# A decoder layer on eight cores: head stacks built through DRAM instead of by selection matmuls, three buffers of exponentials, and FFN weights issued by ScalarE

### Which function is being tuned?

```python
# x (32, 128, 256); 16 heads of 16; per sequence:
x = x + causal_attention(layernorm(x), Wq, Wk, Wv) @ Wo.T          # scale 16 ** -0.5
q = (layernorm(x) @ Wq.T + bq) * 16 ** -0.5                         # cross-attention
k = ctx @ Wk.T + bk
v = k @ Wv.T + bv                                                   # values from the keys
logits = q @ k (per head) + mask + side                             # side (32, 128, 128)
x = x + softmax(logits) @ v @ Wo.T + bo
h = quantize_rows(layernorm(x))                                     # 8-bit integers per row
c = silu(h @ ternary(w_gate).T) * (h @ ternary(w_up).T)             # inner size 1024
x = x + quantize_rows(c) @ ternary(w_down).T
```

### What was edited?

The queries and keys of sequences 2 and 3 of the self-attention, and all four queries of the cross-attention, go to their stacks through DRAM, as k2 did: SyncE stores the two parts and loads them with 8 DMAs of one unit each. Their picks and the copies of the picked banks are gone; q1 and k1 of sequences 0 and 1 keep theirs. The factor SCALE (1/4) moves from the pick matrix of the queries to the keys (the leads and rests of k1, k_full and its bias, undone in the cross values by 1/SCALE). p_full and p_lo get a third buffer. ScalarE issues the three loads of the FFN weights (1 MB each) in the midst of its list, where SyncE issued them right behind the other inputs. The lists of calls of TensorE, ScalarE, VectorE and GpSimd and the order of the banks are written anew.

```diff
-NBUF = 2
+NBUF = 3
...
+STACKED = {"q1": (2, 3), "k1": (2, 3), "q2": (0, 1, 2, 3)}
...
+            def stack_parts(b, *names):
+                for n in names:
+                    sp.wait_ge({"q1": q_lo, "k1": k_lo, "q2": q2_lo}[n], b + 1)
+                    sp.dma_start(scratch[n][b].rearrange("s (k p) t -> p (s k) t", p=P),
+                                 part[n][:, :, :, b * T:(b + 1) * T].rearrange("p s k t -> p (s k) t")).then_inc(parts_stored[n], 16)
+                for n in names:
+                    sp.wait_ge(parts_stored[n], 16 * (STACKED[n].index(b) + 1))
+                    stacked, which = stack["cross" if n == "q2" else "self"], (1 if n == "k1" else 0)
+                    for half in range(H2):
+                        for slot, s in enumerate(PART_OF_SLOT[n[0]]):
+                            base = half * R + slot * DH
+                            rows = scratch[n][b, s].rearrange("(h a d) t -> a d h t", a=H2, h=H8)[half]
+                            sp.dma_start(stacked[base:base + DH, which, :, b * T:(b + 1) * T], rows).then_inc(stacks_in[n][b], 16)
...
...
+            load_weight("wo2")
-            for n in FFN:
-                sp.dma_start(ffn_raw[n][:, :], a[n]).then_inc(ffn_in[n], 16)
...
+            stack_parts(2, "q1", "k1")
+            stack_parts(3, "q1", "k1")
+            swap_bias()
+            stack_cross_keys()
+            stack_parts(0, "q2")
+            stack_parts(1, "q2")
+            stack_parts(2, "q2")
+            stack_parts(3, "q2")
...
+            def stacked(n, b):
+                if b in STACKED[n]:
+                    pe.wait_ge(stacks_in[n][b], H2 * 4 * 16)
+                else:
+                    picks_out(pe, n, b)
...
-                nc.scalar.copy(parts_of("k1", 0, b), per_tile(columns("k", b))).then_inc(k_hi, 1)
+                nc.scalar.activation(parts_of("k1", 0, b), per_tile(columns("k", b)), ACT.Copy, scale=SCALE).then_inc(k_hi, 1)
...
+            def load_ffn():
+                for n in FFN:
+                    act.dma_start(ffn_raw[n][:, :], a[n]).then_inc(ffn_in[n], 16)
```

More of the change, by code:

```diff
@@ L191, in build @@
         scratch_k2 = nc.dram_tensor("parts_k2", (2, D, TOK), F16).ap()
+        scratch = {n: nc.dram_tensor("parts_" + n, (B, 2, D, T), F16).ap() for n in ("q1", "k1", "q2")}
         side_n, side_t = sb("side_n", [P, B, T], F32), sb("side_t", [P, B, T], F32)
@@ L221, in build @@
         k2_stored, k2_in, out_done = sem("k2_stored"), sem("k2_in"), sem("out_done")
+        parts_stored = {n: sem("stored_" + n) for n in ("q1", "k1", "q2")}
+        stacks_in = {n: {b: sem(f"stack_{n}_{b}") for b in STACKED[n]} for n in STACKED}
+        bias_scaled = sem("bias_scaled")
         nm_set, ones_set, const_set, filler_set, heads_ready, ident_ready = sem("nm_set"), sem("ones_set"), sem("const_set"), sem("filler_set"), sem("heads_ready"), sem("ident_ready")
@@ L225, in build @@
         q_hi, q_lo, k_hi, k_lo, v_hi, v_lo = sem("q_hi"), sem("q_lo"), sem("k_hi"), sem("k_lo"), sem("v_hi"), sem("v_lo")
-        pick_ps = {n: sem("pick_ps_" + n) for n in ("q1", "k1", "q2")}
-        pick_act, pick_dve = {n: sem("pick_act_" + n) for n in ("q1", "k1", "q2")}, {n: sem("pick_dve_" + n) for n in ("q1", "k1", "q2")}
+        pick_ps = {n: sem("pick_ps_" + n) for n in ("q1", "k1")}
+        pick_act, pick_dve = {n: sem("pick_act_" + n) for n in ("q1", "k1")}, {n: sem("pick_dve_" + n) for n in ("q1", "k1")}
         k2_ps, k2_full, k2_hi, k2_lo = sem("k2_ps"), sem("k2_full"), sem("k2_hi"), sem("k2_lo")
@@ L256, in picked @@
         def picked(n, b, r):
-            name, which = ("cross" if n == "q2" else "self"), (1 if n == "k1" else 0)
-            return stack[name][:, which, :, b * T:(b + 1) * T].rearrange("p (k r j) t -> p r j k t", k=KT, r=2)[:, r]
+            return stack["self"][:, 1 if n == "k1" else 0, :, b * T:(b + 1) * T].rearrange("p (k r j) t -> p r j k t", k=KT, r=2)[:, r]
         def picked_bank(ap):
@@ L401, in _, with stack_cross_keys, swap_bias, load_weight @@
         def _(sp):
+            def stack_parts(b, *names):
[11 more added lines that the diff above has]
+                            sp.dma_start(stacked[base:base + DH, which, :, b * T:(b + 1) * T], rows).then_inc(stacks_in[n][b], 16)
+            def stack_cross_keys():
+                sp.wait_ge(k2_lo, KT)
+                for s in range(2):
+                    sp.dma_start(scratch_k2[s].rearrange("(k p) t -> p k t", p=P), part["k2"][:, s, :, :]).then_inc(k2_stored, 16)
+                sp.wait_ge(k2_stored, 16 * 2)
+                for half in range(H2):
+                    for slot, s in enumerate(PART_OF_SLOT["k"]):
+                        base = half * R + slot * DH
+                        rows = scratch_k2[s].rearrange("(d a h) t -> a d h t", a=H2, h=H8)[half]
+                        sp.dma_start(stack["cross"][base:base + DH, 1, :, :], rows).then_inc(k2_in, 16)
+            def swap_bias():
+                sp.wait_ge(posn_ready, 1)
+                for i in range(2):
+                    sp.dma_start(pos_sw[i * R:(i + 1) * R, :, :], pos_n[(1 - i) * R:(2 - i) * R, :, :]).then_inc(possw_in, 16)
+            def load_weight(n):
+                sp.dma_start(w[n][:, :, :], a[n]).then_inc(w_in[n], 16)
+            def load_output_bias():
+                sp.dma_start(bias_q[:, :], a["bq"]).then_inc(out_bias_in, 16)
+                sp.dma_start(bias_o[:, :], a["bo"].partition_broadcast(P)).then_inc(out_bias_in, 16)
             sp.dma_start(x[:, 0, :], a["x"][:, 0, :]).then_inc(x_in[0], 16)
@@ L418, in _ @@
             sp.dma_start(side_t[:, :, :], a["side_t"]).then_inc(side_in, 16)
[L419 to L423, removed]
-            for n in FFN:
-                sp.dma_start(ffn_raw[n][:, :], a[n]).then_inc(ffn_in[n], 16)
[L427 to L439, removed]
+            load_weight("wo1")
+            load_weight("wq2")
+            load_output_bias()
+            load_weight("wo2")
[7 more added lines that the diff above has]
+            stack_parts(3, "q2")
             for b in range(B):
@@ L759, in _ @@
             picks("q1", 0)
+            turn_rows(1)
             picks("k1", 0)
             self_values(0)
+            queries(1)
+            keys(1)
+            turn_rows(2)
             plain_scores(0, 0)
-            turn_rows(1)
             plain_scores(0, 1)
-            keys(1)
-            cross_keys(0)
+            turn_rows(3)
+            queries(2)
             picks("k1", 1)
+            keys(2)
+            queries(3)
+            turn_max(0)
             self_values(1)
-            queries(1)
@@ L770, in _ @@
-            turn_max(0)
-            cross_keys(1)
-            turn_rows(2)
             picks("q1", 1)
             turned_scores(0, 0)
-            self_values(2)
+            keys(3)
             plain_scores(1, 0)
-            queries(2)
-            keys(2)
+            cross_keys(0)
             plain_scores(1, 1)
             turned_scores(0, 1)
-            turn_rows(3)
+            self_values(2)
             weighted_values(0, 0)
             turn_max(1)
-            queries(3)
-            picks("q1", 2)
+            cross_keys(1)
@@ L786, in _ @@
             turned_scores(1, 0)
+            plain_scores(2, 0)
             weighted_values(0, 1)
-            picks("k1", 2)
-            keys(3)
+            self_values(3)
+            plain_scores(2, 1)
+            turned_scores(1, 1)
             turn_y(0)
-            turned_scores(1, 1)
-            plain_scores(2, 0)
+            weighted_values(1, 0)
+            turn_max(2)
             project(0)
-            weighted_values(1, 0)
-            picks("q1", 3)
-            cross_values(0)
@@ L797, in _ @@
[L797 to L803, removed]
             turned_scores(2, 0)
             plain_scores(3, 0)
+            cross_values(0)
+            weighted_values(1, 1)
+            turned_scores(2, 1)
+            plain_scores(3, 1)
+            turn_query_rows(0)
+            weighted_values(2, 0)
             turn_y(1)
             cross_queries(0)
-            sum_sizes(0)
@@ L809, in _ @@
[L809 to L812, removed]
             turn_max(3)
             project(1)
-            picks("q2", 0)
+            weighted_values(2, 1)
+            sum_sizes(0)
             turned_scores(3, 0)
-            weighted_values(2, 1)
+            turn_query_rows(1)
+            turn_y(2)
+            cross_queries(1)
+            project(2)
+            turned_scores(3, 1)
+            weighted_values(3, 0)
@@ L818, in _ @@
+            cross_values(1)
             plain_scores(4, 0)
-            turn_query_rows(1)
-            turned_scores(3, 1)
+            turn_query_rows(2)
+            weighted_values(3, 1)
             plain_scores(4, 1)
-            cross_queries(1)
-            turn_y(2)
-            weighted_values(3, 0)
+            cross_queries(2)
+            turn_y(3)
+            sum_sizes(1)
             turn_max(4)
-            project(2)
```

(245 more changed lines are left out.)

212 lines of the change are left out of this document (76 added, 136 removed), and 22 rows, old and new, of the table USES.

### What does the profiler show before the change?

The page is one execution under the profiler, slowest core; times in us unless marked ns, Lnnn a source line. Parts: engine busy times, 40 slices in busy tenths (PEclk is TensorE's granted clock), DMA queues, the critical chain, the costliest instruction groups (busy, mean ns, idle before and its releaser), DMA issues.

```text
span 120.2 us, 3396 instructions; the slowest of 8 cores (118.8 to 120.2 us)
## 1 busy us (share of the span) xinstructions
PE 105.8 (88%) x1228; PEld 74.2 (62%) x1232; DVE 86.9 (72%) x233; ACT 92.6 (77%) x197; POOL 68.8 (57%) x90
## 2 busy tenths in 40 slices
PE   5797999999999989997999999999989959868581
PEld 1274747688778758874867777776666625434460
DVE  3318884086887977798888786788888998867851
ACT  4026186855698959989799988889799988899960
POOL 5221012095779396869559869848786855140641
PEclk9999999999999999999999999999999996899999
DMA  2979786699943399600000000000000000000022
GB/s 50 181 156 375 224 108 165 176 208 323 384 177 108 83 175 136 85 8 0 0 0 8 0 5 0 0 0 5 5 0 5 0 0 0 0 5 0 0 83 92
DMA packets 5439, 10.01 MB, mean 83 GB/s; under 512 B 1456, under 2 KB 3248, under 8 KB 4912
## 3 DMA queue, kind: packets, MB, share of 16 engines
q1 hardware_dynamic: 5136, 9.74, 32.4%
q10 hardware_dynamic: 288, 0.07, 0.3%
HBM read 8.63 MB, written 1.05 MB: 80 GB/s over the span
## 4 chain that ended last, share of the span: by engine, by line
PE 50%; DVE 22%; issue 8%; ACT 8%; POOL 6%; DMA 3%; ACTq 0%; POOLq 0%; DVEq 0%
PE bank L473 8%; PE bank L677 5%; DVE neg_max L1314 4%; PE pair L516 4%; PE pair L562 4%; PE bank L497 3%; PE bank L526 3%; DMA x<-in_x 3%; PE pair L620 2%; PE pair L629 2%; PE bank L667 2%; PE pair L590 2%; DVE y_sum L1332 2%; PE pair L603 2%; PE pair L633 2%
## 5 line engine op out<-in xcount | busy, mean ns | idle before, releaser
L1666 POOL TENSOR_TENSOR p_lo<-p_full 128x512 f16<-128x512 f32 x32 | 33.6, 1067 | 11.9 <-ACT p_full L958 11.8
L1314 DVE TENSOR_REDUCE neg_max<-pair 128x8 f32<-128x1024 f32 x16 | 19.5, 1220 | 7.4 <-PE pair L590 7.3
L958 ACT ACTIVATE p_full<-pair 128x512 f32<-128x512 f32 x32 | 18.4, 608 | 2.3 <-PE pair L633 2.3
L1676 POOL TENSOR_TENSOR row_rstd<-row_ve,minus_half 128x1 f32<-128x1 f32 x8 | 5.1, 643 | 10.1 <-DVE row_ve L1355 10.0
L1625 POOL TENSOR_TENSOR rstd<-ve,minus_half 128x1 f32<-128x1 f32 x4 | 2.3, 580 | 13.1 <-DVE ve L1259 13.1
L677 PE MATMUL bank<-wo,yt 128*128 128x256 f32 x32 | 9.4, 421 | 0.0
L1672 POOL TENSOR_TENSOR y<-y_sum,l_inv 128x128 f32<-128x128 f32 x14 | 6.3, 450 | 4.6 <-DVE l_inv L1333 4.4
L473 PE MATMUL bank<-h_t,wq 128*128 128x128 f32 x64 | 8.8, 280 | 0.0
L932 ACT CAST stack_self<-pair 128x512 f16<-128x512 f32 x14 | 7.6, 594 | 1.4 <-PE pair L516 1.4
L562 PE MATMUL pair<-bits 64*128 64x512 bf16 (+1 forms) x64 | 8.0, 325 | 0.6 <-issue 0.4
L1692 POOL TENSOR_TENSOR c<-c,gate 128x512 f32<-128x512 f32 x4 | 5.1, 1276 | 5.6 <-ACT c L1045 5.2
(11 more groups left out here) (189 smaller groups left out, 318.9 us busy)
## 6 DMA issues: line engine op xcount, KB each, us to landing
raw_gate<-in_gate SPq DMA_DIRECT2D x1, 1024.0 KB, 13.4
raw_up<-in_up SPq DMA_DIRECT2D x1, 1024.0 KB, 16.2
raw_down<-in_down SPq DMA_DIRECT2D x1, 1024.0 KB, 17.9
stack_cross<-parts_k SPq DMA_DIRECT2D x8, 128.0 KB, 5.0
wq<-in_wq SPq DMA_DIRECT2D x2, 256.0 KB, 7.9
wk<-in_wk SPq DMA_DIRECT2D x2, 256.0 KB, 7.2
wv<-in_wv SPq DMA_DIRECT2D x2, 256.0 KB, 7.7
ctx_t<-in_ctx_t SPq DMA_DIRECT2D x1, 512.0 KB, 8.6
```

The lines of the kernel that those rows point to most:

```text
L958: nc.scalar.activation(p_full[i % NBUF][:, half * H4:(half + 1) * H4, :], per_head(bank[2 + half]), ACT.Exp).then_inc(exp_done, 1)
L1314: nc.vector.tensor_reduce(nm, pair[first][:, :, :].rearrange("p n (h t) -> p n h t", t=T), AXX, ALU.max, negate=True).then_inc(max_done, 1)
L1666: nc.gpsimd.tensor_tensor(p_lo[i % NBUF][:, own, :], p_full[i % NBUF][:, own, :], leads_of(i)[:, own, :], ALU.subtract).then_inc(pl_done, 1)
```

### How fast was the old version?

| | before |
|---|---|
| time, median of 3 runs | 122.18 us (121.91 to 124.11) |
| profiled execution: time, span of the slowest core | 122.0 us, 120.2 us |
| PE busy | 105.8 us (88%) |
| ACT busy | 92.6 us (77%) |
| DVE busy | 86.9 us (72%) |
| POOL busy | 68.8 us (57%) |
| PE, ACT busy of the 20 us from 20 to 40 | 19.61, 14.17 |
| of 40 to 60 | 18.41, 17.49 |
| of 60 to 80 | 19.57, 18.04 |
| of 80 to 100 | 17.90, 18.38 |
| DMA | 5439 packets, 10.01 MB |
| chain of waits, by engine | PE 50%, DVE 22%, issue 8%, ACT 8%, POOL 6%, DMA 3% |

### What was predicted before the run?

The path was taken to run mostly through TensorE's instructions, ScalarE and VectorE close behind. 122.2 - 3.0 (picks) - 1.5 (ScalarE, third buffer) + 1.0 (waiting) gave near 118.7 us, 115.5 to 122.5 in 8 cases of 10.

### What happened to the run time?

Change in run time: +18.5%.

| | before | after |
|---|---|---|
| time, median of 4 runs each | 123.15 us | 144.75 us |
| ratio | | 1.185 (1.179 to 1.191) |
| profiled execution: time, span of the slowest core | 122.0, 120.2 us | 144.8, 143.0 us |
| PE, ACT busy | 105.8, 92.6 us | 108.4, 84.5 us |
| matmuls | 1228 | 1168 |

The change made the kernel slower by 18.5%, where faster was forecast. Every ratio here is of fast runs alone, because part of the runs of a kernel fall in a slower state; the times in us are medians over all runs. The last two rows of the table locate it: the whole loss, 24.3 us, stands ahead of the first cross scores, and behind them the changed kernel is 1.5 us faster (in the profiled execution, on the core that took longest).

The account below looks back on a forecast made before the run.

Parts of the forecast that it names:

- most latency hides; I take 1 us of waiting: On the stacks' DMA path through SyncE: added latency mostly hidden by earlier source rows and lighter input loads, costing 1 us.
- the input loads no longer carry them ahead of the stacks: On SyncE: input loads without the FFN weights ahead, one reason most stack latency hides, within the 1 us of waiting.
- The gain, forecast at 4.5 us: On the critical path: 3.0 us from picks removed, plus 1.5 us for ScalarE's evacuations with the third buffer of exponentials.
- taking five picks off the chain of waits as 3.0 us: In the chain of waits: five of the eight removed picks stand there, 0.54 to 0.61 us each, about 3.0 us off.
- 1.5 us more for ScalarE and the third buffer: On ScalarE: sixteen evacuations go, 9.5 us in all; 1.5 us counted on the path together with the third exponentials buffer.
- The way to the other side: SyncE's chain runs late: first query stack lands near 61 us, similar slips at units 2 and 3, about 125 us; slower 0.12.
- 10 us for a pair of stacks: On SyncE: a pair of queries and keys holds it for 10 us; two pairs from about 22 us end at 42.

### Why was the prediction wrong?

Forecast were 118.7 us and a 62% chance of faster; measured were 144.75 us, 18.5% slower (17.9 to 19.1%).

**Main cause.** The stacks that now go through DRAM arrive after TensorE's fixed list asks for them, and in the longest of these waits, from 36 to 44 us, no compute engine works. With the scores reading other stacks, so that neither the stores and loads nor picks were there, the kernel took 0.990 of the time before (0.984 to 0.997), about 121.1 us (123.1 us by the median of all its ten runs, against 122.3 us); with only the stacks of the self units 2 and 3 so replaced it took 1.053. Taken away in this order, the self stacks' way is worth 16 us (1.185 less 1.053, of 122) and the cross queries' 7.7 us.

**The step that failed: "most latency hides; I take 1 us of waiting".** That term was 24 us (1.185 less 0.990). On the slowest core TensorE waited 13.5 us at unit 2's scores, 3.5 at unit 3's and 3.1 at unit 4's, 20 in all, and worked at a lower clock for some microseconds after each wait. Three things were missed:

- The transfers of the FFN weights were moved, not removed. The prediction said that the input loads no longer carry them ahead of the stacks; it did not ask where they land instead. ScalarE issued them at 29 us, between the loads of unit 2's queries and keys, and a load of the queries issued at 29.5 us then took 10.4 us to land. With seven eighths of these weights not loaded, the kernel took 134.1 us, 10 us less. The Trainium skill, page DMA: Bandwidth & Descriptors, section Issuing engines are not separate DMA queues, states that DMAs started by ScalarE and SyncE run on the same 16 DMA engines and interleave; the trace agrees, with 10.4 us beside that traffic and 2.1 us by the median for the cross queries' loads after it.
- A store takes far longer right behind loads that its engine has just issued. Unit 2's store was issued 0.3 us after the last of 0.9 MB of inputs and took 7.6 us. With those inputs moved behind unit 2's stacks, its store took 2.5 us (4.9 without the move) and unit 3's 8.6 us (3.7 without it), and the kernel was slower than without the move (138.6 against 134.1 us, both with the FFN weights cut). The Trainium skill's same page, section Queues, rings and completion order, has each DMA engine take the descriptors of an issuer's ring in order, and both stores fit that. Whether the order on SyncE's ring or only the load on the shared DMA engines holds the store back is open, as no run issued it from another engine.
- Even so, the way is long. With the FFN weights and these inputs both nearly gone, 136.5 us were measured, no better than with the FFN weights alone cut: on four cores unit 3 still waited 1.9 to 4.7 us and unit 4 0.9 to 3.4 us. SyncE issues 16 loads, most of 0.43 us each, for a pair before it turns to the next, and the cross keys' 1 MB stands ahead of the first query stack. How much of the 24 us is length and how much contention stays rough: 10 us went with the FFN weights, and up to 14 stay with the way itself, the slower clock behind its waits and whatever the cut kernels lost by the constants that GpSimd writes in them. A shorter way (fewer and larger loads, or a second issuer) was not tried, nor what its small packets cost (18880 DMA packets in place of 5439).

**The gain, forecast at 4.5 us, was 1.2 us (0.4 to 2.0).** The picks did go: ScalarE's copies fell from 22 to 6 and its busy time by 8 us. But taking five picks off the chain of waits as 3.0 us, and 1.5 us more for ScalarE and the third buffer, was too much: with no stack to wait for, on one core of each kernel, 4.2 us were gained behind the first cross scores and 2.2 us lost ahead of them. What the third buffer gives by itself was not tried.

**The way to the other side was named, and mis-sized.** The prediction had SyncE's chain run late to 125 us, with the first query stack in at 61 us; it was asked for at 75 us and in at 78. Its forecast of 125 us took SyncE for 10 us for a pair of stacks, by the rows of the cross keys, in a quieter stretch; the two pairs held it for 17.6 and 19.2 us. It also priced one slip at a time. The steps are in series: a slip of unit 2 delays unit 3's parts, the cross queries computed from that unit's result, and so the query stacks; waits in series add up.

**The clock.** In the 15 us in which TensorE worked 1.5, the granted clock was 1.00 up to 34 us, the level of 2.4 GHz, and 0.50 from 36 us on, the level of 1.2 GHz; it was 1.00 again from 50 us. It was 0.50 once more from 56 to 62 us and from 80 to 86 us, so that the means are 0.78 from 45 to 57, 0.87 from 57 to 78.5 and 0.58 from 78.5 to 86 us; a score matmul that took 216 ns took up to 311 ns. This price is not in the waits: TensorE waited 20 us for stacks, and their way cost 24 us. Behind the first cross scores, where TensorE waits for no stack any more, its 576 matmuls kept it busy for 53.9 us at 0.91, and that part took 64.1 us; with no stack to wait for anywhere, the same 576 took 51.2 us at 0.96, and the part 61.4 us. So 2.7 of the 4 us between go with the slower clock there, and the rest was not measured apart. The Trainium skill, page TensorE: Matmul & The Clock Gate, section What's actually happening, says that the throttled state is the default and "activity releases the throttle"; the trace agrees, with 1.00 from 50 us after work from 45 us on, while the third fall came only near 80 us, when its wait had ended at 78.5.

### What carries over to other kernels?

When work is moved from an engine to a DMA, price the way in the traffic of its own stretch: what its issuer put ahead of it, what another issuer starts beside it, and how many issues and hops stand in one order until the consumer asks. A load that is merely issued later, by another engine, has to be placed again on the DMA timeline. In a kernel whose engines run fixed lists, to test a cause let the consumer read data that is there already; putting old instructions back at new places measures the places.

### What did the runs show of the hardware?

- A store from SBUF to DRAM of 128 KB was in after 2.5 us with nothing just ahead of it on its issuer's queue, after 7.6 and 8.6 us right behind 0.9 MB of loads from the same issuer, and after 5.2 and 6.8 us right behind the cross keys' 1 MB of loads.
- Loads of 32 KB landed after 2.1 us by the median in a quiet stretch, and after up to 11.2 us while three loads of 1 MB from another issuer were under way.
- An issue on SyncE took 0.43 us as a rule, 1.7 to 1.8 us for single ones even in stretches with a DMA share of 0.23 and 0.17, and 3.3 us once, beside the three loads of 1 MB.
- TensorE's granted clock was 1.00 up to 34 us, 0.50 in the rest of a hole of 13.5 us without a matmul, and 1.00 again at 50 us, behind matmuls from 45 us on.
